# Pacing the first ten table gathers by one-hot matrices instead of GpSimd additions, in an embedding-and-bilinear tower on eight cores

## The edit

Of the sixty gathers the first ten (k from 0 to 9) are no longer followed by an addition. After gather k GpSimd waits until 4 (k + 1) one-hot matrices are made, forty in all, and goes on with the next gather. From gather 10 on the additions stand as before; their count starts anew. On ScalarE's queue the load of the row numbers (3.9 KB) now stands ahead of the load of the first list of ids (256 KB).

```diff
-SPACE = 240
+ONEHOTS_PER_GATHER, SPACE = 4, 240
...
+    EARLY_GATHERS = len(LOOKED_COUPLES) * SLICES // ONEHOTS_PER_GATHER
...
                         ).then_inc(gathered[n], 16)
                         k = 2 * BLOCKS * n + 2 * c + x
-                        if k:
-                            pool.wait_ge(spaced, k)
+                        if k < EARLY_GATHERS:
+
+                            pool.wait_ge(onehot_made, ONEHOTS_PER_GATHER * (k + 1))
+                            continue
+                        if k > EARLY_GATHERS:
+                            pool.wait_ge(spaced, k - EARLY_GATHERS)
                         pool.tensor_tensor(space[:, 1, :], space[:, 0, :], space[:, 0, :], ALU.add
                                            ).then_inc(spaced, 1)
 
         @block.scalar
         def _(act):
+            act.dma_start(row_of[:, :], row_of_in).then_inc(row_of_loaded, 16)
             load_looked_ids(act, 0)
-            act.dma_start(row_of[:, :], row_of_in).then_inc(row_of_loaded, 16)
             act.dma_start(consts[:, :], consts_in).then_inc(consts_loaded, 16)
```

## The program it belongs to

```python
# 40 embedding tables of 64 columns, 1000 to 125000 rows; ids is (2048, 40)
e = jnp.stack([tbl_f[ids[:, f]] for f in range(40)], axis=1)        # (2048, 40, 64)
p, q = e[:, rowidx], e[:, colidx]                                   # all 780 pairs i < j
z = jnp.einsum('bie,fie,bif->bi', p, param, q)                      # param (64, 780, 64)
h = jnp.concatenate([z, dense_ctx], axis=1)                         # (2048, 796)
h = jnp.maximum(h @ W_top1 + b_top1, 0.0)                           # 512
h = jnp.maximum(h @ W_top2 + b_top2, 0.0)                           # 256
y = h @ W_top3
```

## Baseline

| What | Value |
|---|---|
| Time of the kernel, median of 3 (range) | 202.85 us (202.7 to 202.87) |
| The profiled execution's own time | 204.29 us |
| Its span on the slowest core (core 3) | 202.7 us |
| Spans of cores 0 to 7 | 199.8, 198.4, 198.8, 202.7, 198.0, 200.8, 199.1, 199.7 us |
| TensorE busy on core 3 | 191.4 us (94%) |
| TensorE busy from 10 to 20, 20 to 30, 30 to 40, 40 to 50 us | 8.03, 9.56, 9.96, 8.76 of 10 us each |
| TensorE busy from 50 to 120 us | 70.0 of 70 us |
| VectorE, GpSimd busy | 140.8 us (69%), 95.4 us (47%) |
| Gather on GpSimd, 60 of them | mean 961 ns, the last starts at 110.4 us |
| Addition on GpSimd, 60 of them | mean 620 ns |
| Share of the 16 DMA engines from 10 to 20, 20 to 30, 30 to 40 us | 1.02, 0.90, 0.15 |

### Its profile

The page is one execution under the profiler, slowest core; times in us unless marked ns, Lnnn a source line. Parts: engine busy times, 40 slices in busy tenths (PEclk is TensorE's granted clock), DMA queues, the critical chain, the costliest instruction groups (busy, mean ns, idle before and its releaser), DMA issues.

```text
span 202.7 us, 4067 instructions; the slowest of 8 cores (198.0 to 202.7 us)
## 1 busy us (share of the span) xinstructions
PE 191.4 (94%) x1494; PEld 117.4 (58%) x1494; DVE 140.8 (69%) x141; ACT 14.3 (7%) x34; POOL 95.4 (47%) x125
## 2 busy tenths in 40 slices
PE   6269999979999999999999999999999999999995
PEld 5047446635665555566555556666555566668582
DVE  0099999957877778877777897878788978880000
ACT  2000000100000000010000000010000100010032
POOL 0699899889888888899888000000000000000000
PEclk9958999999999999999999999999999999999999
DMA  3899960214397676574345432323331000000000
GB/s 47 203 180 270 265 229 17 63 39 116 23 334 226 172 212 178 186 232 156 89 126 126 110 101 64 97 80 83 99 107 52 2 3 0 2 3 0 0 0 3
DMA packets 13148, 21.76 MB, mean 107 GB/s; under 512 B 2709, under 2 KB 2854, under 8 KB 13128
## 3 DMA queue, kind: packets, MB, share of 16 engines
q1 hardware_dynamic: 10758, 19.13, 32.7%
q0 software_dynamic: 1920, 1.97, 5.3%
q10 hardware_dynamic: 450, 0.40, 1.4%
HBM read 21.48 MB, written 0.00 MB: 106 GB/s over the span
## 4 chain that ended last, share of the span: by engine, by line
PE 89%; DMA 4%; another core or an unknown queue 3%; SPq 1%; ACT 1%; issue 1%; ACTq 0%
PE T L402 46%; PE z L416 21%; PE T L366 9%; PE T L441 6%; DMA looked_tables<-tbl 4%; PE turn L378 3%; PE turn L366 2%; PE T L470 2%; PE z L423 1%; SPq L230 1%; PE T L476 1%; ACT pT L282 0%; PE z L428 0%; ACT h L309 0%
## 5 line engine op out<-in xcount | busy, mean ns | idle before, releaser
L349 DVE TENSOR_TENSOR prod<-T,pT 128x1024 f32<-128x1024 f32 x100 | 116.1, 1218 | 31.8 <-PE T L402 22.6
L402 PE MATMUL T<-pT,w 64*128 64x256 f32 x800 | 97.8, 389 | 1.2 <-ACT pT L282 1.2
L402 PEld LDWEIGHTS T<-pT,w 64*128 64x128 f32 x800 | 74.3, 186 | 29.5 <-issue 23.7
L259 POOL DMA_INDIRECT stage<-tbl,idx x60 | 57.6, 961 | 14.7 <-POOL space L266 9.0
L416 PE MATMUL z<-prod,consts_sb 128*32 128x512 f32 x384 | 46.2, 598 | 0.0
L266 POOL TENSOR_TENSOR space<-space 128x240 f32<-128x240 f32 x60 | 37.2, 620 | 1.1
L324 DVE TENSOR_SCALAR onehot<-looked_ids_sb,row_of_sb 125x512 f32<-125x512 int32 x40 | 24.5, 689 | 8.8 <-DMA row_of_sb<-row_of 8.8
L366 PE MATMUL T<-onehot,looked_tables 125*64 125x256 f32 x128 | 18.3, 426 | 6.2 <-DMA looked_tables<-tbl 5.8
L416 PEld LDWEIGHTS z<-prod,consts_sb 128*32 128x32 f32 x384 | 10.0, 109 | 22.3 <-issue 22.3
L366 PEld LDWEIGHTS T<-onehot,looked_tables 125*64 125x64 f32 x128 | 10.0, 152 | 14.8 <-issue 13.5
L282 ACT COPY pT<-turn 128x256 f32<-128x256 f32 x16 | 6.0, 372 | 104.5 <-PE turn L378 70.3
(11 more groups left out here) (19 smaller groups left out, 13.0 us busy)
## 6 DMA issues: line engine op xcount, KB each, us to landing
w<-param SPq DMA_DIRECT2D x50, 256.0 KB
looked_tables<-tbl SPq DMA_DIRECT2D x10, 224.0 KB
w_sb<-w SPq DMA_DIRECT2D x7, 256.0 KB, 3.6
looked_ids_sb<-looked_ids SPq DMA_DIRECT2D x4, 256.0 KB
stage<-tbl,idx POOLq DMA_INDIRECT x60
w_sb<-w SPq DMA_DIRECT2D x1, 512.0 KB
looked_tables<-tbl SPq DMA_DIRECT2D x10, 26.0 KB
looked_ids_sb<-looked_ids ACTq DMA_DIRECT2D x1, 256.0 KB, 6.3
```

What stands on the lines that cost most here:

```text
L259: pool.indirect_dma_start(out=stage[:, n, c, x, :], out_offset=None, in_=tables[f][:, :], in_offset=bass.IndirectOffsetOnAxis(ap=idx[:, c, ...
L349: dve.tensor_tensor(prod[:, b % PROD_RING, half, :, :, :], T_slot(h).rearrange("p (t v n) -> p t v n", t=2, v=UNITS_PER_HALF), couples_of( ...
L402: mm = pe.matmul(T_slot(h)[:, UNIT * t + B * v:UNIT * t + B * (v + 1)], w[rows, b % W_RING, cols], pT[rows, couple, :], start=True, stop=True)
```

## Forecast, written ahead of the run

TensorE, gapless from 50 us, was bound by the first bilinear product's wait for the fourth looked-up couple. 202.85 - 2.6 = 200.25 us, plus 0.2 for another core with a late table: 200.45; predicted 200.4 us, range 199.2 to 201.8.

## Timing with the edit

The kernel now needs 3.3% more time.

| What | Before | After |
|---|---|---|
| Median (range, executions) | 202.86 us (202.70 to 202.89, 4) | 214.42 us (207.94 to 231.93, 4) |
| The profiled execution's own time | 204.29 us | 217.84 us |
| Span of its slowest core | 202.7 us | 216.3 us |
| Ratio, from the executions of 210.99 and 207.94 us | | 1.0327, 95% interval 1.0199 to 1.0455 |

Forecast was 200.4 us. The changed kernel is slower, and it scatters, which the kernel before hardly did. The ratio leaves out the profiled execution too.

What follows compares the result with a forecast made beforehand.

Steps and rivals of the forecast that it cites:

- the first gathers keep their pace: GpSimd's first gathers: four one-hot matrices at TensorE's pace take 1.7 us, against 1.85 us before, so no couple waits.
- the couples behind follow: TensorE on core 3: couples behind the third and fourth come earlier too, once those two fall to TensorE's pace.
- the 2.6 us of core 3: Lookup on core 3, the slowest: third and fourth couples at TensorE's pace save 1.23 + 1.37 = 2.6 us.

## Afterwards

### Why the prediction was wrong

**The slow part was named rightly.** The prediction said that GpSimd's additions slow VectorE's one-hot matrices, and that without them the third and fourth looked-up couples fall to TensorE's 3.45 us. They did: on the slowest core of the changed kernel forty one-hot matrices took 15.93 us, where they took 24.49 on the slowest core before, and the couples came 3.45 us apart instead of 4.68 and 4.82; on all eight cores the third and fourth together took 6.9 to 7.5 us. Of the changed kernel's eight cores seven ended at 193.8 to 201.4 us, against 198.0 to 202.7 before. The prediction said that moving the load of the row numbers gains nothing by itself, and alone it measured a ratio of 1.0011 (0.9986 to 1.0035).

**The step that failed: "the first gathers keep their pace", and with it "the couples behind follow".** The first was derived from the time of four one-hot matrices, 1.7 us against 1.85 us between two gathers before (the trace has the 1.85, though not the rows that the prediction names for it), and took for granted that a gather costs GpSimd 0.96 us whatever VectorE does. That figure came from a kernel in which an addition stood between every two gathers. With VectorE's one-hot matrices running without such breaks one gather took 14.27 us on the late core of the changed kernel, 10.43 us on the late core of the kernel with the gather part alone, and 7.2 to 7.3 us on four cores that weren't late; each time the gathers that had fallen behind were then issued back to back, every 1.21 to 1.25 us. With the additions put back beside the new waits no gather took over 1.10 us. The second took it that TensorE's pace behind the fourth couple doesn't depend on the gathers beside it, and it does: 22.8 us to the next couple instead of 5.5. Being held and then catching up makes a core late only some of the time: with the gather part alone another core had a gather of 10.42 us and seven back to back behind it, and its fifth couple still came 5.5 us after the fourth. The Trainium skill, SBUF — State Buffer, section "Who interferes with whom", says that VectorE's `tensor_scalar` can take the port pair that it shares with GpSimd for a whole instruction when it runs in a two-port mode, and SBUF — State Buffer, section "SBUF: two separate sides", that GpSimd then can't write the descriptors of its DMAs. The held gathers agree (14.27 us against 0.96), and so do the one-hot matrices that last 0.8 us beside an addition and 0.48 alone; no row shows the mode itself, so this cause of the holding is argued.

**The main cause of the measured time** is what came of those back-to-back gathers: TensorE ran at a fraction of its pace just after it had begun the bilinear products. In the profiled execution this struck one core, and in two of the three others one core ended 6 to 8 us behind the rest, of which there is no trace. On the traced core the fifth couple came 22.8 us after the fourth instead of 5.5, and the core ended at 216.3 us where one that started its products at the same time ended at 196.5. Further kernels show that the missing additions do it; the second and third of them differ from the first by additions alone:

| Kernel | Back-to-back gathers beside the first products | Fourth to fifth couple, by core |
|---|---|---|
| GpSimd waits after its first gather until all one-hot matrices are made, then issues nine without additions | nine on every core | 17.1 to 25.1 us on four cores of one die, 5.5 on the others; on a second chip 18.3 to 24.5 and 5.5 |
| The same with four without additions | four | 8.9 to 13.2 us on four cores of one die, 5.5 on the others |
| The same with an addition behind each | none | 5.5 us on all eight |
| Four gathers paced by one-hot matrices, the others after all of them, an addition behind each | none | 5.5 to 5.9 us on all eight |
| The change with the additions put back | none | 5.5 us on all eight; 201.62 us, ratio 0.9961 (0.9942 to 0.998) |

The kernel with nine took 220 us or more in all thirteen executions on two chips. The kernels of the third and the last row ran on a chip on which it never ran; but the kernel of the fourth row ran on the chip where the one with nine made four cores late, so the chip isn't the difference. The last kernel is the change without its fault: its 201.62 us shows what the faster lookup is worth.

**Not noticed: the additions did two jobs.** The prediction counted them only as a cost to VectorE. With them no gather was held, and no two gathers stood back to back.

**The size was too large as well.** The forecast took the 2.6 us of core 3. But the time is that of whichever core is slowest, and once the couples follow at TensorE's pace that is the core whose first couple comes last, for which a late table is enough and where nothing is to be gained. In the changed kernel core 5 shows it; its chain of waits:

```profile
2.91 11.90 DMA looked_tables<-tbl
14.81 0.24 issue
15.05 15.88 PE T L371 x128
```

TensorE started there at 15.05 us, 3.1 us later than on core 3 of the profile before, and the core ended at 201.4 us with every couple at 3.45 us. With the additions back the gain was 202.53 - 201.62 = 0.9 us, not 2.4. Part of core 3's lateness before was also not the lookup: it needed 202.7 - 30.8 = 171.9 us from its fourth couple to its end, and the seven others 170.3 to 170.4. The others ended 1.9 to 4.7 us before it, where the prediction put 2 to 4.

**What stays open** is by what means gathers of GpSimd slow TensorE down. In the slow stretch the DMA engines are nearly idle (share 0.14) and VectorE mostly waits (1.00 us busy in 6 us). The few instruction loads aren't in the way either (a single packet on the late core between 26 and 50 us, 0.3% of the time of the DMA engines). The granted clock reads 1.00 at first and 0.50 later, so by these records the lower clock doesn't start the slow stretch. In each profile of the kernels with nine or four gathers back to back the slow cores were the four of one die, die 1 on one chip and die 0 on another, and with the gather part alone, on the first of these chips, the latest core was one of die 1 in all five executions. This points to something that the cores of a die share; no run here tests that. Back-to-back gathers aren't the only way into it either: 2 of 37 executions of the kernel before and 1 of 12 of the repaired one had a core that ended at 209 us or later. The Trainium skill, TensorE: Matmul & The Clock Gate, section "Seeing it yourself", warns that the records of the granted clock can be unreliable; the late results under a clock of 1.00 would fit, but nothing here shows the real clock.

### What to carry to other kernels

Work that only fills time on one engine may be what keeps another engine and the DMA queue in step; before it is taken out, ask what each of its neighbours will do without the pause, and take no duration from rows in which the pause was present. When VectorE runs a long row of `tensor_scalar` over SBUF, look at the longest GpSimd gather beside it, not at the median (0.96 us here, with one of 14.27), and leave a small GpSimd operation between gathers. On a program of several cores compare the distance between two milestones on every core: 5.5 to 5.7 us on seven and 22.8 on the eighth found the fault at once, where busy shares (94% and 91%) said little.

### What the hardware showed that was not expected

- A GpSimd gather that normally takes 0.96 us lasted up to 14.3 us (14.27, 10.43, 10.42, 7.2) while VectorE made one-hot matrices of 0.48 us each. With one addition of 0.6 us behind each gather the longest took 1.10 us.
- TensorE was slowed down by gathers that it doesn't wait for, on the cores of one die: nine gathers at 1.21 to 1.25 us apart stretched 5.5 us of its work to 17 to 25 us, four stretched it to 9 to 13 us, and at 1.73 us apart, with an addition between, they left it at 5.5 us.
- The slow stretch struck the four cores of one die together and spared the other die, with the same program and the same gather times on both.
- The trace gives the starts of matmuls well ahead of their results in such a stretch: the fifth couple's last records start by 32 us, and its copy waits until 48.81 us. The releaser is then shown as "remote", and the engines that wait for TensorE tell the true pace.
